# Norm products, a shift's place in the DMA queue and the first writes of a column attention rearranged at the stage boundaries

## The edit

At the entry of a feed-forward model, the queue issues the first token shift in front of the value and output weights, and the six small loads of query and key scales become one (their table is laid out on the host). VectorE's and ScalarE's norm of pair 4 keeps its place, but VectorE waits for the scaled table in front of it.

At the end of each attention, fewer centring and variance products stand between the last tiles: pairs 0 and 1 alone, and the centring of pair 2. The others follow the attention in one row, pair by pair, ahead of the first up product. The third up product gets banks of its own (`pt`) and can be issued without waiting for Gelu. VectorE takes over two of the last output copies from ScalarE.

In the column attention, the key loads of a sequence are issued in front of its query loads and counted apart, and the reordering of keys waits for the keys alone. The writes of sequence 1 are issued only when the loads of sequence 0 have landed. The last norms come in one row, and the value product of pair 1 moves into the loop over sequences.

```diff
 
 
-def load_attention_weights(sp, K, n):
+def load_query_key_weights(sp, K, n):
 
     S, d, l = K.s, K.d, n % DEPTH
-    part = lambda k: slice(k * INNER, (k + 1) * INNER)
     for k in range(2):
-        sp.dma_start(K.stage[:, part(k)], d["L0_ffn_wqkv"][l, :, part(k)]).then_inc(S.wa_w[k], 16)
+        part = slice(k * INNER, (k + 1) * INNER)
+        sp.dma_start(K.stage[:, part], d["L0_ffn_wqkv"][l, :, part]).then_inc(S.wa_w[k], 16)
     sp.dma_start(K.rot, d["c_rot"]).then_inc(S.wa_in, 16)
-    for k, name in enumerate(("L0_ffn_q_scale", "L0_ffn_k_scale")):
-        sp.dma_start(K.cols[:, 2 * k], d[name][l].partition_broadcast(P)).then_inc(S.wa_in, 16)
-        for h in range(2):
-            sp.dma_start(K.cols[:, 2 * k + 1, h * 32:(h + 1) * 32],
-                         d[name][l, (1 - h) * 32:(2 - h) * 32].partition_broadcast(P)).then_inc(S.wa_in, 16)
-    sp.dma_start(K.stage[:, part(2)], d["L0_ffn_wqkv"][l, :, part(2)]).then_inc(S.wa_w[2], 16)
-    sp.dma_start(K.wo[:], d["L0_ffn_wo"][l].rearrange("(c p) n -> p c n", p=P)).then_inc(S.wa_in, 16)
+    sp.dma_start(K.cols[:], d["c_scales"][l].partition_broadcast(P)).then_inc(S.wa_in, 16)
+
+
+def load_value_weights(sp, K, n):
+
+    S, d, l = K.s, K.d, n % DEPTH
+    part = slice(2 * INNER, 3 * INNER)
+    sp.dma_start(K.stage[:, part], d["L0_ffn_wqkv"][l, :, part]).then_inc(S.wa_w[2], 16)
+    sp.dma_start(K.wo[:], d["L0_ffn_wo"][l].rearrange("(c p) n -> p c n", p=P)).then_inc(S.wa_wo, 16)
...
         if begin < 0:
-            load_attention_weights(sp, K, n)
+            load_query_key_weights(sp, K, n)
             sp.wait_ge(S.f_z, n // DEPTH + 1)
             for q in range(2):
                 sp.wait_ge(S.ln_nrm, entry + q + 1)
                 load_shifted(sp, K, n, q)
+                if q == 0:
+                    load_value_weights(sp, K, n)
         load_mlp_weights(sp, K, n)
...
@@ -671,14 +683,14 @@
         if begin < 0:
             centre(0)
             centre(1)
-            for p in range(ahead + 1):
+            for p in range(ahead):
                 centre(p + 2)
                 variance(p)
             pe.wait_ge(S.wa_lo, 3 * n + 2)
         for i in range(begin, LAST):
             if 0 <= i + LEAD < TILES:
                 query_key(pe, K, n, i + LEAD, K.proj)
-            if due(i) is not None and i > FIRST:
+            if due(i) is not None:
                 if due(i) + 2 < PAIRS:
                     centre(due(i) + 2)
                 variance(due(i))
...
@@ -696,10 +708,6 @@
                 project(i - 2)
             if 0 <= i + LEAD - 1 < TILES:
                 turn_tile(i, i + LEAD - 1, 1)
-            if i == TILES - 1:
-                gate_variance(pe, K, n, 0)
-            if i == TILES:
-                gate_centre(pe, K, n, 3)
             if 1 <= i <= TILES:
                 attend(i - 1)
             if 0 <= i + LEAD - 1 < TILES:
@@ -708,18 +716,17 @@
                 scores(i + 1)
             if i == TILES - 2:
                 gate_centre(pe, K, n, 0)
+            if i == TILES - 1:
+                gate_variance(pe, K, n, 0)
                 gate_centre(pe, K, n, 1)
-            if i == TILES - 1:
+            if i == TILES:
                 gate_variance(pe, K, n, 1)
                 gate_centre(pe, K, n, 2)
-            if i == TILES:
-                gate_variance(pe, K, n, 2)
-                gate_centre(pe, K, n, 4)
-        gate_variance(pe, K, n, 3)
-        gate_centre(pe, K, n, 5)
-        gate_variance(pe, K, n, 4)
-        gate_centre(pe, K, n, 6)
-        gate_variance(pe, K, n, 5)
+        gate_centre(pe, K, n, 3)
+        for p in range(2, PAIRS - 2):
+            gate_variance(pe, K, n, p)
+            gate_centre(pe, K, n, p + 2)
+        gate_variance(pe, K, n, PAIRS - 2)
 
     def vector(dve):
         def maxima(i):
...
@@ -733,6 +740,11 @@
                 dve.wait_ge(S.f_pv, TILES * n + i - 1)
             dve.tensor_copy(K.ptb[:, i % 2, 0], blocks(pt[0][:])).then_inc(S.f_p0, 1)
 
+        def keep_output(i):
+            dve.wait_ge(S.f_pv, TILES * n + i + 1)
+            dve.wait_ge(S.f_wo, TILES * n + i - 3)
+            dve.tensor_copy(K.ot[:, i % 4], K.ob[:]).then_inc(S.f_ot, 1)
+
         def inverses(i):
             dve.wait_ge(S.f_ex, 2 * TILES * n + 2 * i + 2)
             dve.reciprocal(K.rden[:, i % 2], K.den[:, i % 2]).then_inc(S.f_rd, 1)
...
@@ -760,13 +772,13 @@
                 maxima(i)
             if i == TILES - 1:
                 inverses(i)
+            if 1 <= i <= TILES:
+                keep_probabilities(i - 1)
+            if i == TILES - 1:
+                keep_output(i - 1)
             if i == TILES:
                 gate_normal(dve, K, n, 0)
-            if 1 <= i <= TILES:
-                keep_probabilities(i - 1)
-            if i == TILES:
-                gate_normal(dve, K, n, 1)
-                gate_split(dve, K, n, 0)
+                keep_output(i - 1)
             if LATE < i < TILES - 1:
                 maxima(i + 1)
             if 0 <= j < TILES:
...
@@ -784,15 +796,14 @@
                 maxima(i + 1)
             if i % 4 == 1 and i >= 5:
                 residual((i - 5) // 4)
-            if due(i) is not None and i > FIRST:
+            if due(i) is not None:
                 normal(due(i))
             if i % 4 == 0 and 0 <= i and i // 4 + 2 < PAIRS:
                 high_parts(dve, K, n, i // 4 + 2)
-        gate_normal(dve, K, n, 2)
-        gate_normal(dve, K, n, 3)
-        gate_split(dve, K, n, 1)
-        for p in range(4, PAIRS):
+        for p in range(1, PAIRS):
             gate_normal(dve, K, n, p)
+            if p in (4, 6):
+                gate_split(dve, K, n, (p - 4) // 2)
 
     def scalar(act):
         act.preload_act_table_set("natural_log_exp_and_others")
...
@@ -861,30 +872,27 @@
                 keep_probabilities(i - 1)
             if 0 <= i < TILES:
                 exponentials(i)
-            if LATE + 1 < i <= TILES + 1:
+            if LATE + 1 < i < TILES:
                 keep_output(i - 2)
-            if i == TILES - 1:
-                gate_square(act, K, n, 0)
-                gate_square(act, K, n, 1)
-            if i == TILES:
-                gate_inverse_root(act, K, n, 1)
-                gate_square(act, K, n, 2)
             if LATE < i <= TILES:
                 keep_probabilities(i - 1)
             if i == TILES - 1:
+                gate_square(act, K, n, 0)
                 gate_inverse_root(act, K, n, 0)
+            if i == TILES:
+                gate_square(act, K, n, 1)
             if 1 <= i <= LATE:
                 keep_output(i - 1)
             if 0 <= j - 1 < TILES:
                 keep_queries(act, K, n, j - 1, pt[0])
             if 0 <= j < TILES:
                 inverse_norms(j)
-        gate_square(act, K, n, 3)
-        for p in range(2, PAIRS - 2):
+        gate_inverse_root(act, K, n, 1)
+        gate_square(act, K, n, 2)
+        for p in range(2, PAIRS):
+            if p + 1 < PAIRS:
+                gate_square(act, K, n, p + 1)
             gate_inverse_root(act, K, n, p)
-            gate_square(act, K, n, p + 2)
-        gate_inverse_root(act, K, n, PAIRS - 2)
-        gate_inverse_root(act, K, n, PAIRS - 1)
 
     def gpsimd(pool):
         def normalise(i):
...
@@ -937,11 +945,13 @@
     final = n == 2 * DEPTH - 1
     feeds = last and not final
     summed = n // DEPTH * PAIRS
+    up_bank = lambda x, side: K.pt[1 - side] if x == 2 else (K.proj if side else K.sc)[x if x < 2 else (x - 3) % 2]
 
     def sync(sp):
         if (n + 1) % DEPTH:
             sp.wait_ge(S.f_wo, TILES * (n + 1))
-            load_attention_weights(sp, K, n + 1)
+            load_query_key_weights(sp, K, n + 1)
+            load_value_weights(sp, K, n + 1)
             for q in range(2):
                 sp.wait_ge(S.ff_y, PAIRS * n + q + 1)
                 load_shifted(sp, K, n + 1, q)
...
@@ -981,9 +991,11 @@
             if m == 0:
                 pe.wait_ge(S.g_lo, PAIRS * n + p + 1)
             for side in (1, 0):
-                bank = (K.proj if side else K.sc)[x % 2]
-                if x >= 2:
-                    pe.wait_ge(S.gl if side else S.u, UPS * n + x - 1)
+                bank = up_bank(x, side)
+                if x >= 3:
+                    pe.wait_ge(S.gl if side else S.u, UPS * n + x - (1 if x > 4 else 2))
+                elif x == 2:
+                    pe.wait_ge(S.g_t, PAIRS * n + 7 - side)
                 elif side:
                     pe.wait_ge((S.g_ln, S.g_t)[x], PAIRS * n + (4, 3)[x])
                 else:
...
@@ -1035,13 +1047,12 @@
                 mm = pe.transpose(K.pt[p % 2][:, q * P:(q + 1) * P], K.X[:, t0:t0 + P], K.ident[:])
             mm.then_inc(S.fin_t, 1)
 
+        gate_variance(pe, K, n, PAIRS - 1)
         up(0)
-        gate_variance(pe, K, n, PAIRS - 2)
-        gate_centre(pe, K, n, PAIRS - 1)
         up(1)
-        gate_variance(pe, K, n, PAIRS - 1)
+        up(2)
         for x in range(UPS):
-            if x >= 2:
```

(99 more changed lines are left out.)

## The program it belongs to

```python
def _layer(x, wqkv, qs, ksc, wo, lg, lb, w1, b1, w2, b2):
    h = shift_token(x)               # half of the channels, one token later
    q, k, v = jnp.split(h @ wqkv, 3, axis=-1)
    ...
    q = l2norm(q) * qs
    k = l2norm(k) * ksc
    q, k = rotary_xpos(q, k)
    o = local_attention(q, k, v)     # 8 heads of 64, windows of 64 tokens
    x = x + o @ wo
    h = shift_token(x)
    mu, var = h.mean(-1, keepdims=True), h.var(-1, keepdims=True)
    h = (h - mu) / jnp.sqrt(var + 1e-05) * lg + lb
    a, g = jnp.split(h @ w1 + b1, 2, axis=-1)
    return x + (a * jax.nn.gelu(g, approximate=False)) @ w2 + b2

# column attention, 16 heads of 8, softmax over axis 2
scores = jnp.einsum('neax,nebx->neab', Q * scale, K * scale)
A = jax.nn.softmax(scores, axis=2)
Out = jnp.einsum('neab,neax->neax', A, V)

x = x + linear_attention(_layernorm(x))
x = x + ffn(_layernorm(x))              # two layers
x = x + column_attention(_layernorm(x))
x = x + ffn(_layernorm(x))              # two layers
```

## Baseline

| | |
|---|---|
| time, median of 3 runs | 1831.04 us (1827.69 to 1834.07) |
| profiled execution | 1828.47 us, span 1826.7 us |
| granted TensorE clock, mean | 0.975 |
| PE busy | 1696.1 us, 93% |
| DVE busy | 1373.4 us, 75% |
| ACT busy | 1313.0 us, 72% |
| POOL busy | 1125.1 us, 62% |
| DMA | 74.80 MB moved, mean 41 GB/s |

### Profiler output for the unedited kernel

One profiled execution on the slowest core, in us unless ns is written; L12 is line 12 of the kernel. 1 busy time (PEld: TensorE's weight loads), 2 busy tenths in 40 slices (PEclk: granted clock), 3 DMA queues, 4 the chain that ended last, 5 costly groups with the idle time before them and its releaser, 6 DMA issues. The chain is left out here.

```text
span 1826.7 us, 43522 instructions
## 1 busy us (share of the span) xinstructions
PE 1696.1 (93%) x15560; PEld 1104.3 (60%) x15560; DVE 1373.4 (75%) x2360; ACT 1313.0 (72%) x4482; POOL 1125.1 (62%) x1011
## 2 busy tenths in 40 slices
PE   7998899999889999999799999799999899999999
PEld 4664577775557777655344444467776556777655
DVE  4553899994679999546788886699995588999645
ACT  4444688887348888745799998688888437888853
POOL 3553899994379999602322121799996278999730
PEclk8998999999999999999899999999999999999999
DMA  2002111102011110201756651211102102110201
GB/s 64 2 2 56 24 28 32 26 19 71 26 25 35 31 25 19 53 15 26 125 91 102 98 93 30 69 28 30 25 19 54 49 1 54 25 31 19 46 22 44
DMA packets 71453, 74.80 MB, mean 41 GB/s; under 512 B 17652, under 2 KB 55240, under 8 KB 69192
## 3 DMA queue, kind: packets, MB, share of 16 engines
q1 hardware_dynamic: 71240, 72.03, 19.1%
HBM read 27.99 MB, written 10.49 MB: 21 GB/s over the span
## 5 line engine op out<-in xcount | busy, mean ns | idle before, releaser
L428 POOL TENSOR_TENSOR rsum<-pa,pb 128x512 f32<-128x512 f32 x256 | 324.7, 1288 | 55.6 <-DVE pa L346 37.2
L807 ACT ACTIVATE ffn_prob<-sc,ffn_nmax 128x128 f32<-128x128 f32 x928 | 327.6, 387 | 5.7 <-DVE ffn_nmax L728 5.7
L894 POOL TENSOR_TENSOR ffn_prob<-ffn_prob,ffn_rden 128x512 f32<-128x512 f32 x256 | 265.3, 1057 | 70.5 <-DVE ffn_rden L738 70.3
L437 POOL TENSOR_TENSOR rsum<-rsum,ffn_rnt 128x512 f32<-128x512 f32 x256 | 261.5, 1042 | 10.9 <-ACT ffn_rnt L829 8.6
L807 ACT ACTIVATION_READ_ACCUMULATOR ffn_prob<-sc,ffn_nmax 128x1 f32 x928 | 210.3, 227 | 0.0
L356 DVE TENSOR_TENSOR pb<-proj,ffn_tab 128x512 f32<-128x512 f32 x236 | 161.6, 685 | 59.4 <-ACT rn L398 58.8
L336 PE MATMUL pt<-ident,rsum 128*128 128x128 f32 x960 | 154.7, 285 | 14.8 <-POOL rsum L437 12.0
L336 PEld LDWEIGHTS pt<-ident,rsum 128*128 128x128 f32 x960 | 101.3, 141 | 96.0 <-ACT ffn_ptb L815 70.4
L728 DVE TENSOR_REDUCE ffn_nmax<-sc 128x4 f32<-128x512 f32 x232 | 148.5, 681 | 14.4 <-PE sc L622 11.6
L365 DVE TENSOR_REDUCE ffn_ss<-rn 128x16 f32<-128x1024 f32 x128 | 154.7, 1209 | 0.0
L632 PE MATMUL pt<-ident,ffn_prob 128*128 128x128 f32 x1024 | 143.2, 278 | 11.3 <-POOL ffn_prob L894 10.9
(11 more groups left out here) (275 smaller groups left out, 4380.7 us busy)
## 6 DMA issues: line engine op xcount, KB each, us to landing
ffn_v<-ffn_v SPq DMA_DIRECT2D x128, 128.0 KB, 2.3
column_ks<-qk_parts SPq DMA_DIRECT2D x64, 128.0 KB
rn<-Y SPq DMA_DIRECT2D x32, 128.0 KB, 2.3
qk_parts<-column_hi SPq DMA_DIRECT2D x64, 64.0 KB, 1.7
qk_parts<-column_lo SPq DMA_DIRECT2D x64, 64.0 KB, 1.7
column_qs<-qk_parts SPq DMA_DIRECT2D x32, 128.0 KB
column_qs<-qk_parts SPq DMA_DIRECT2D x64, 64.0 KB
rn<-Y SPq DMA_DIRECT2D x32, 127.5 KB, 2.4
```

Of the source, the lines that this page charges most:

```text
L428: pool.tensor_tensor(K.sm[:, r, w], K.m1[:, r, w], K.m2[:, r, w], ALU.add).then_inc(S.f_sum, 1)
L437: pool.tensor_tensor(heads(K.sm[:, r, w]), heads(K.sm[:, r, w]), K.rnt[:, r, w * HEADS:(w + 1) * HEADS].unsqueeze(2).broadcast_to([P, HEAD ...
L807: ins = act.activation(K.prob[:, r, e, k], score_banks(i)[e][:, tokens(k)], ACT.Exp, bias=K.nmax[:, r, e, k:k + 1], accum_out=K.den[:, r, ...
L894: pool.tensor_tensor(K.prob[:, r, e], K.prob[:, r, e], K.rden[:, r, e].unsqueeze(2).broadcast_to([P, 4, P]), ALU.mult).then_inc(S.f_pn, 1)
```

## On the chip

Faster: a run takes 1.4% less time than it did.

The changed kernel takes 1803.69 us (median of 4 runs, 1800.36 to 1806.25) against 1830.74 us beside it (1827.69 to 1834.07): a ratio of 0.9858, 95% interval 0.9837 to 0.9880.

The account below looks back on a forecast made before the run. The prediction took waits at stage boundaries, not the steady loops, as what changes: column entry 3.5 us, feed-forward entries 4 us, attention to gated part 5 us. Sum 12.5 us, trimmed to 11 us: 1820 us, range 1810 to 1829 us.

Parts of the forecast that it names:

- third up product: Attention to gated part, four times: it fits in front of Gelu; counted with the last Exp at 1.3 us each.
- the boundary from attention to gated part: Between attention and gated part, four times: last Exp earlier, third up product in front of Gelu; 1.3 us each, 5 us.
- earlier last Exp: At each attention's end: PE meets fewer norms, more ScalarE work remains behind it; the last Exp gains perhaps 1 us.
- The prediction's worst case: Postponed norms chain on ScalarE and PE, each boundary loses 2 us, late sequence 1 eats column entry's gain: 1835 us.
- The feed-forward entries: Feed-forward entry, twice: token shift first in the queue, ahead of value and output weights; about 2 us each, 4 us.
- The column entry: Column attention's start, once: queries land earlier, key copy no longer waits for them, scores start earlier; counted 3.5 us.
- The fear that sequence 1 would be late: Column attention: sequence 1, written and loaded later, arrives so late that it eats the gain at the column entry.

## Review

### Why the prediction was wrong

The forecast was 1820 us, 11 us less than before; the direction was right and the size was too small by more than half.

**Main cause: a term was missing.** The step that failed is the boundary from attention to gated part, counted at 1.3 us each for an earlier last Exp and a third up product in front of Gelu, 5 us in all. With the changes at these four boundaries alone the kernel got about 18 us faster. The prediction priced the boundary by starts and ends of operations, and its sum has no term for TensorE's granted clock. In the kernel before TensorE waits 4.3 us at each attention's end for the last norm, Gelu's table and the first gate; the clock falls within the wait, behind it it is still 0.50, and 2.4 us of matmuls take 4.4 us. The four places hold a mean clock of 0.76 over 14 us each, and 1.00 after the change. Filling the wait of the old kernel with four useless products brought the clock back to 1.00, shortened the four gated parts by 10.1 us, and made the whole kernel faster, 1824.9 against 1829.4 us (ratio 0.9971, interval 0.9957 to 0.9985), with more work in it. So the largest single part of the gain is not less work or a shorter chain, but the same work at 2.4 instead of 1.2 GHz. The change keeps the clock twice over: with its norm order and the third up product put back behind the first gates the wait is 1.5 us, with the old norm order and the third up product in front of Gelu 2.9 us, and the clock stayed at 1.00 four times of four in the first case and three of four in the second. The section "HAM oscillation" of "TensorE: Matmul & The Clock Gate" in the Trainium skill describes this pattern for waits on DMAs. Here the trace shows it for a wait on ScalarE and VectorE.

**The third up product was undercounted.** The prediction said that it fits in front of Gelu, and then counted 1.3 us a boundary for it and the earlier last Exp together, with 1 us for the Exp: that leaves 0.3 us for six matmuls that start 0.23 us apart. Moving all up products behind the last variance does not make them late for Gelu, since the first is ready before the 1.28 us table load has ended. Putting it back in the changed kernel lengthened each gated part by 1.4 us, 5.7 us in all, and the kernel from 1803.7 to 1810.9 us; so it is worth some 6 to 7 us, where the prediction's 5 us for all four boundaries left it about 1 us.

**The earlier last Exp was right.** Forecast "perhaps 1 us". In layer 4, where no other stage change is mixed in, the attention with its norms takes 251.1 us instead of 252.1 us. It is a balance: the attention's last output is added about 2.1 us sooner (the step from pair 6 to pair 7 is 16.8 instead of 18.9 us), and the postponed norms take 1.2 us more behind it (12.7 instead of 11.5 us from there to Gelu's table). The prediction's worst case, in which the postponed norms form a chain that costs 2 us a boundary, was thus real, but at 1.2 us smaller than what it paid for.

**The boundaries together.** Counted 5 us. With the boundary changes alone the kernel takes 1812.2 us, ratio 0.9902, about 18 us less: 10.1 us clock, 5.7 us third up product, some 4 us last Exp (0.9 us four times by the stages of the trace; not tried alone), less about 2 us that other stages take back.

**The feed-forward entries were right in size, half by luck.** Counted 2 us each, because the token shift stood behind the value and output weights in the DMA queue. The first pair's output is done 1.4 us earlier in the first entry and 3.2 us in the second: 4.6 us for 4 us forecast. In the first entry the reason holds: the shift lands 3.0 instead of 4.4 us behind its issue, and that gives 1.4 of the 1.9 us by which the first projection starts earlier. In the second entry it took 2.95 us before the change and 2.94 us after it; the projection starts 2.6 us earlier because the first products of the stage run at 1.00 instead of 0.50. The queue still matters there. In two kernels with the old queue order whose clock happened to be 1.00 at an entry (the first entry of the one with useless products, the second of the one with only the third up product moved), the shift was issued 5.9 us behind the table load, took 6.8 and 6.3 us to land, and the projection started only after 16.0 and 15.9 us, against 11.5 us with the new order at 1.00. So at a full clock the new order is worth 4.4 us, and at the slow clock of the kernel before between 0 and 1.4 us: the forecast of 2 us each lay between the two and fits neither.

**The column entry was right in size, half wrong in its reasons.** Counted 3.5 us; the first scores come 3.1 us earlier. The whole stage is 4.3 us shorter, but the other 1.2 us are a clock fall at its end that also stayed away in a kernel whose column attention was the old one. The prediction expected the queries some 3 us earlier, without sequence 1's writes beside the loads and with the keys issued first. They land 1.1 us earlier. From the first load's issue to the last query's landing it takes 11.3 us without sequence 1's writes beside the loads and 12.4 us with them, so holding them and issuing the keys first gave 1.1 us together (not tried apart). The other 2.0 us is the copy of the keys, which no longer stands behind the last query. The norms did end 1.5 us earlier as forecast (their last part on DVE starts 17.9 instead of 19.4 us behind the table load), but the scores did not wait for them. The fear that sequence 1 would be late is not borne out: 251.6 us from first to last start of scores, before 251.4 us.

**What stays open.** Other clock falls come and go between kernels that differ only elsewhere: the step from pair 5 to pair 6 near an attention's end takes 26.3 us in some traces and 27.6 to 27.9 us in others, and in one of the longer ones the granted clock was 0.57 over 4 us of it. Moves of this kind took back part of what the useless products had gained, and they blur every total by a few us. What decides them was not tried.

### What to carry to other kernels

Where TensorE waits some microseconds in a kernel that is otherwise dense, read the granted clock of the stretch behind the wait, and add the price of the slow matmuls there to the price of the wait. Here 4.3 us of waiting cost another 2.1 to 2.9 us each time, a wait of 2.9 us cost more once in four, and a wait of 1.5 us never. Work that can be drawn into such a wait is then worth more than its own duration, and a few useless products put there are a quick test of how much. Look at every such wait: at the column attention's entry TensorE waits 1.26 and then 2.84 us, and even in the changed kernel the clock falls there, for 10 us.

Before a gain is put down to a change, compare the granted clock of the same stretch in both kernels. At the second feed-forward entry and at the column attention's end it had moved for no reason that the change shows, and up to 4 us of the 27 us hang on that.

Where a chain must be postponed to let an earlier one end sooner, compare both ends: here 2.1 us won against 1.2 us lost.

### What the runs showed of the hardware

- In waits of 4.29 us, between dense matmuls, TensorE's granted clock fell four times out of four and was 0.50 behind them; in and behind waits of 1.52 us it stayed at 1.00, four times out of four; behind waits of 2.9 us it fell once in four.
- Before the first scores of the column attention it fell with a wait of 2.84 us, and was 0.50 for the 10 us from 860 to 870 us.
- The 128x512 products of the up projection, three to a result, started 0.43 us apart at 0.50 and 0.23 us apart at 1.00.
- Sixteen useless products more (four at each boundary) made the kernel 4.5 to 5.3 us faster.
- A token shift issued 5.9 us into its stage, behind the value and output weights on the same queue, reached DVE 6.3 and 6.8 us later; issued 8.6 us into it, 2.95 us later; issued in front of these weights, 2.9 to 3.0 us later.
